# Squares of q and k on ScalarE instead of POOL, in the projection stage of a decoder layer

## The diff under test

The squares are made by ScalarE's Square function. Those of block n are made in block n+1, between the scaled copies of the taps of v and those of q; those of the last block stand after its Silus. POOL keeps the waits for the Silus ahead of the issue of `gate_rows`, for n up to 5.

```diff
 # scalar engine
+            def square(p):
+                def step(n):
+                    u = n % 2
+                    act.wait_ge(silu_done[p], n + 1)
+
+                    act.wait_ge(rows_mm, max(n - 1, 0))
+                    act.activation(squares[:, u, 2 * p:2 * p + 2, :], qkv[:, u, 2 * p:2 * p + 2, :], ACT.Square
+                                   ).then_inc(squared[p], 1)
+                return step
...
             for n in range(NBLK):
                 scaled_taps(2)(n)
+                if n >= 1:
+                    square(0)(n - 1)
+                    square(1)(n - 1)
                 scaled_taps(0)(n)
...
                 silus(1)(n)
+            square(0)(last)
+            square(1)(last)
             keep_values(0)(last)
             keep_values(1)(last)
             keep_rows(last)
 # POOL
-            def square(p):
-                def step(n):
-                    u = n % 2
-                    pool.wait_ge(silu_done[p], n + 1)
-
-                    pool.wait_ge(rows_mm, max(n - 1, 0))
-                    pool.tensor_tensor(squares[:, u, 2 * p:2 * p + 2, :], qkv[:, u, 2 * p:2 * p + 2, :],
-                                       qkv[:, u, 2 * p:2 * p + 2, :], ALU.mult).then_inc(squared[p], 1)
-                return step
...
                 if n == 2:
                     gate_rows(3)
-                square(0)(n)
-                square(1)(n)
                 if n <= 5:
+                    for p in range(2):
+                        pool.wait_ge(silu_done[p], n + 1)
                     gate_rows((1, 2, 4, 5, 6, 7)[n])
                 if n == 6:
                     pool.wait_ge(gate_in, 16 * NBLK)
```

## The computation

```python
q = jax.nn.silu(_dwconv(hs @ Wq, conv_q))          # 4 taps
k = jax.nn.silu(_dwconv(hs @ Wk, conv_k))
v = jax.nn.silu(_dwconv(hs @ Wv, conv_v))
beta = jax.nn.sigmoid(hs @ Wb)
def _l2norm(x):                                     # of q and k, per head of 64
    return x * jax.lax.rsqrt(jnp.sum(x * x, -1, keepdims=True) + 1e-06)
attn = jnp.where(strict, -(kb @ sw(k)), 0.0)        # kb = k * beta, chunks of 32
T = jnp.linalg.inv(jnp.eye(chunk, dtype=q.dtype) - attn)
```

## The kernel as it stood

| | us |
|---|---|
| time, median of 3 runs | 1453.32 (1452.68 to 1458.87) |
| profiled execution, its own time | 1457.75 |
| profiled execution, span | 1456.0 |
| busy in the span: TensorE, VectorE, ScalarE, POOL | 1285.7, 926.4, 637.2, 529.2 |

### Its profile

The page is one execution under the profiler, slowest core; times in us unless marked ns, Lnnn a source line. Parts: engine busy times, 40 slices in busy tenths (PEclk is TensorE's granted clock), DMA queues, the critical chain, the costliest instruction groups (busy, mean ns, idle before and its releaser), DMA issues. The chain is left out here.

```text
span 1456.0 us, 24868 instructions
## 1 busy us (share of the span) xinstructions
PE 1285.7 (88%) x8361; PEld 974.0 (67%) x8361; DVE 926.4 (64%) x1725; ACT 637.2 (44%) x1208; POOL 529.2 (36%) x462
## 2 busy tenths in 40 slices
PE   7889556789999999759999999979989999999895
PEld 2434356678888888638777887754667777777553
DVE  7899778569999999636666566656622222222396
ACT  4444249857777777613343333322023233233223
POOL 4556500015555554513223322211334444444211
PEclk9999878889999999869999999989999999999998
DMA  5898685743333333212232222123021111111354
GB/s 115 224 230 243 161 243 165 237 113 102 102 87 87 86 101 94 88 37 77 77 106 92 70 64 66 62 88 119 0 69 62 64 62 63 62 62 66 108 169 135
DMA packets 147260, 155.04 MB, mean 106 GB/s; under 512 B 63424, under 2 KB 112160, under 8 KB 145632
## 3 DMA queue, kind: packets, MB, share of 16 engines
q1 hardware_dynamic: 132704, 120.16, 28.0%
q0 software_dynamic: 8224, 29.11, 7.8%
q10 hardware_dynamic: 6240, 4.53, 1.0%
HBM read 101.44 MB, written 42.86 MB: 99 GB/s over the span
## 5 line engine op out<-in xcount | busy, mean ns | idle before, releaser
L2684 DVE TENSOR_TENSOR hidden<-unit_psum,gate 128x352 f32<-128x352 f32 x71 | 37.2, 524 | 202.1 <-ACT gate L2647 202.1
L2065 POOL TENSOR_TENSOR scores<-scores,score_max 128x1024 f32<-128x1024 f32 x32 | 60.7, 1898 | 194.3 <-DVE score_max L1994 194.3
L523 PE MATMUL proj_psum<-filtered 128*128 128x512 f32 x192 | 96.4, 650 | 24.4 <-DMA filtered<-in_xT 15.0
L1919 ACT ACTIVATE scoresT<-mix_attend_psum 128x512 f32<-128x512 f32 x64 | 38.0, 597 | 178.4 <-PE mix_attend_psum L1813 178.4
L2461 POOL DMA_INDIRECT arena<-x_rows,token_of_slot x71 | 69.0, 972 | 120.1 <-PE unit_psum L2573 103.1
L598 PE MATMUL proj_psum<-window,arena 128*128 128x128 f32 x512 | 74.6, 312 | 39.5 <-issue 19.8
L2598 PE MATMUL unit_psum<-wd,hiddenT 128*128 (+1 forms) x426 | 104.0, 380 | 0.7 <-ACT hiddenT L2655 0.7
L780 DVE SCALAR_TENSOR_TENSOR filtered<-proj_psum,conv_taps,filtered 128x508 f32<-128x508 f32 (+1 forms) x144 | 95.0, 733 | 14.1 <-ACT filtered L645 14.1
L733 ACT ACTIVATE filtered<-proj_psum 32x512 f32<-32x512 f32 x144 | 84.6, 587 | 36.0 <-PE proj_psum L598 32.6
L598 PEld LDWEIGHTS proj_psum<-window,arena 128*128 128x128 f32 x512 | 72.0, 224 | 42.1 <-issue 26.8
L2579 PE MATMUL unit_psum<-wg,rowsT 128*128 x284 | 96.4, 462 | 0.7 <-ACT rowsT L2641 0.7
(11 more groups left out here) (285 smaller groups left out, 3104.9 us busy)
## 6 DMA issues: line engine op xcount, KB each, us to landing
neg_decay_blocks<-in_gw1s POOLq DMA_DIRECT2D x8, 1280.0 KB, 10.5
arena<-in_fir SPq DMA_DIRECT2D x32, 288.0 KB, 3.6
ndg<-filtered SPq DMA_DIRECT2D x8, 1024.0 KB, 5.8
arena<-ndg SPq DMA_DIRECT2D x16, 512.0 KB, 3.9
arena<-in_ctxT SPq DMA_DIRECT2D x16, 512.0 KB, 3.9
arena<-outs SPq DMA_DIRECT2D x32, 256.0 KB, 2.8
window<-value SPq DMA_DIRECT2D x32, 192.0 KB, 3.4
filtered<-in_xT SPq DMA_DIRECT2D x8, 512.0 KB, 5.5
```

Source lines behind the costliest of these rows:

```text
L523: mm = pe.matmul(psum[:, pair_bank(n, p, m % 2), :], wqkv[m // KD][:, k, (m % KD) * 128:(m % KD) * 128 + 128], xT[:, u, k, :], start=(k == ...
L2065: pool.tensor_tensor(sc[:, i % 2, t, :, :], sc[:, i % 2, t, :, :], wide(mx[:, t, :], [128, XH, L], 2), ALU.subtract).then_inc(shifted[t], 1)
```

## A guess before measuring

VectorE and TensorE were taken to limit the first 180 us by turns. 5 + 2 us gained, about 2 to 3 lost, perhaps 1 from earlier x loads: about 5 us net, so 1448 us, range 1438 to 1458.

## Timing with the edit

Change in run time: -0.42%.

The changed kernel takes 1450.30 us, median of 20 runs (1444.39 to 1454.06); the kernel before took 1456.55 us, median of 20 runs beside them (1452.13 to 1461.96). The ratio is 0.9958, 95% interval 0.9946 to 0.9969: about 6 us faster, less than half a per cent but clear of the noise. The profiled execution took 1452.02 us, with a span of 1450.3 us.

A forecast was written before the change was run, and what follows sets the result against it.

The forecast's parts named there:

- The cause: First 180 us: VectorE's small 128x16 operations last until a POOL multiplication ends; at most 17.7 us of VectorE time freed.
- About five blocks give back about 1 us each: Blocks where VectorE is the limit: TensorE has only 1.6 us of slack in 20, so about 5 us gained.
- Perhaps 2 us more: Seventh block: the 4.58 us stall from POOL summing gate rows stays but starts some 3.7 us earlier, gaining perhaps 2 us.
- About 2 to 3 lost at the end and in tight blocks: ScalarE's two added operations cost 0 to 0.3 us a block, and delay the last block's copies of v 2.1 us.
- Perhaps 1 us from the earlier x loads ... if the DMA lets it through: Loads of x come earlier, gaining perhaps 1 us, provided the DMA engines allow it.
- The strongest way to the other side: Squares late for TensorE's row sums, about 1 us in each of eight blocks, 2.1 at the end: about 1463 us; slower 0.14.

## Looking back

### Why the prediction held, and which of its steps missed

The time forecast was 1448 us, with 1438 to 1458 as the range; 1450.3 us was measured, 0.42% less than before where 0.37% was forecast. Some steps were borne out; others were mis-sized, one of them with the wrong sign, so that they cancelled in part.

- **The cause** was named as VectorE's small 128x16 operations, which last until a POOL multiplication ends. It is shown. The copy into `rq` fell from 1486 to 167 ns and VectorE's busy time by 19.6 us over the whole kernel; the copy and the operation on `tanh_beta`, for which 17.7 us were given as the most, freed 15.6 of it. And with POOL's multiplications put back for no purpose, beside the squares on ScalarE, the copy lasted 1491 ns again and the kernel took 1457.87 us against 1453.69 for the kernel before in the same series. So the gain is not that ScalarE makes the squares; it is that POOL does not.

  The Trainium skill, page "SBUF — State Buffer", section "Who interferes with whom", describes this: VectorE and GpSimd (POOL) share one pair of SBUF ports under an exclusive lock, and a VectorE instruction in a 2-port mode, or with two SBUF inputs against a GpSimd instruction that reads SBUF, waits for the whole of the other's instruction, or the reverse; one with at most one SBUF input outside the 2-port modes does not contend. The traces agree: copies, scalar operations and two-input products on SBUF tiles stretched from 0.16 us to as much as 2.45 and 4.58 us and ended with POOL's instruction, while the pair of gram scalings, which read PSUM and one small SBUF tile, took 1.28 us at 119.52 us with a POOL multiplication running until 120.25, as they do without one.

- **"About five blocks give back about 1 us each"**, held down by TensorE's pace. The mechanism is right and the size was low. Where the DMA engines don't interfere, with seven of the eight gate loads (POOL's accumulating loads of gate weights) left out of both kernels, a block went from 17.55 to 15.94 us, 1.6 us each over five blocks. TensorE is then busy 20.00 of 20 us and sets the pace. The 1.6 us of slack in 20 that the prediction read off TensorE's row were nearly the gain.

- **"Perhaps 2 us more" from the seventh block**, where POOL sums gate rows. It gave 3.5 us of lead over the kernel before, and 1.1 us with seven gate loads left out of both kernels. In the kernel before that block's small operations waited for the squares and then, 4.58 and 2.21 us, for the sums; in the changed kernel only for the sums, 2.21 and 2.23 us. From the taps of k of the block before to the taps of v of the last one VectorE needed 15.0 us before (132.19 to 147.23) and 9.9 after (130.74 to 140.65).

- **"About 2 to 3 lost at the end and in tight blocks"** by ScalarE. This term was mis-sized: in the stage nothing of it is seen. A block takes 15.94 us with ScalarE's squares and 15.92 with no squares at all, and from the last block's taps of k to the inverses it is 38.69 us with them and 38.85 without. ScalarE's wait for TensorE shrank from 2.07 to 0.18 us in the tight blocks, so the squares just fitted. What stays open is the far end: without squares the next stage started 2.4 us earlier in the trace, by faster filter passes some 100 us later, and whether the squares have a part in that isn't shown.

- **"Perhaps 1 us from the earlier x loads ... if the DMA lets it through".** This is the step that failed. The DMA did not give 1 us on balance; it took some. It did give at one place: the kernel before had VectorE idle for 3.27 us behind a late x at 101.6 us, and the changed kernel had no such wait. But the lead over the kernel before, 11.5 us at the start of the sixth block, fell to 3.1 us one block later, behind an 8.67 us wait for a store of the grams (the products of k with itself), with the DMA engines' busy share 1.00 and 0.99 in the 40 us before. With seven of the eight gate loads left out of both kernels the change was worth 10.5 us (1450.98 to 1440.47) instead of 6.2, and the 8.67 us wait was gone. So the loads cost the changed kernel more than the one before, by about 4 us in these medians (0.6 to 7.8 by their scatter) and by 2.3 us at the start of the next stage in the traces. A likely reason, not tested by itself, is that its blocks follow each other faster and ask for the same bytes in less time.

So the main cause of the 6 us is shown, and it is POOL's multiplications no longer holding up VectorE: worth 10.5 us with one gate load of eight, where the DMA engines have room. The full DMA engines take back 2 to 4 of them. The forecast reached nearly the same sum by taking too little gain per block, 2 to 3 us for ScalarE that the stage doesn't show, and a DMA term of the wrong sign; that these nearly cancel is luck.

The strongest way to the other side, squares too late for TensorE, did not occur: the trace of the changed kernel has no wait of TensorE for a square, and TensorE was busy 20.00 of 20 us in 60 to 80 us.

### What to carry to other kernels

Look for very small operations with a mean far above their minimum: if they end when an instruction of another engine ends, the other engine's work has a price that its own busy time doesn't show, even where it is off the critical path. Moving that work is worth what the delayed engine gains up to the pace of the next engine, here 1.6 us of a block of 17.6. Then ask what the faster stage demands of the DMA per microsecond; DMA engines that were busy 0.91 and 0.99 of the time before, as here, may be what ends the next wait. And follow the lead to the start of the next stage: of 6.9 us at the start of the inverses 5.4 were left there, as another engine ended the part.

### What the runs showed of the hardware that was not expected

- The wait falls on whichever small operation comes next and not on one kind: with all gate loads mostly on the scalar operation and the copy, with one gate load on the scalar operation (1.18 us) and the two-input product (1.83 us), with the copy at 0.16 us between two POOL multiplications.
- ScalarE went from Copy to Silu, Square and Tanh with one table load of 1283 ns between 20 and 200 us, so the squares brought no further load.
- During the wait for the store TensorE stood still, from 103.4 to 111.4 us; its granted clock was 1.00 in 103 to 106 us, 0.74 in 106 to 109 us and 0.50, which is 1.2 GHz, in 109 to 112 us. So the wait cost TensorE some of its pace as well: its first sixteen matmuls after it, at 111.43 us, took 2.08 us, against 1.16 us for the same sixteen at 109.75 us in the kernel before, at a granted clock of 1.00.
